# The first layer in two halves of 256 tokens, pairs of heads at a time

## What was changed

- The first layer's attention is done in 8 blocks instead of 4 groups: for each half of 256 tokens, the four groups of heads. A step of the loop (`v`, 16 of them) is a pair of heads in one half: two banks of scores by columns, 2 x 384 or 2 x 512 columns, one exponent.
- Row scores, the turned maxima, the latent keys and the turned values take places in turn in one ring of PSUM banks 0 and 1, in the order that `ring_events` lists.
- The gate, output projection, norms and feed-forward are done for each half. Those of the first half up to its first feed-forward norm stand between the steps of the second half's attention, its feed-forward behind the last step. The second half's norms and feed-forward stand between the rounds -4 to 0 of the second layer's pipeline. They use banks 7 (first half) and 2 and 3 (second half); the second layer's scores therefore use one slot (banks 0 and 1) in its first two rounds, and each piece there waits until the piece before has been read.
- Roots are taken by logarithm and exponential throughout, without the table loads for the square root. The dummy matmuls between the layers are gone.
- The masked keys are made by VectorE alone (before: VectorE for the first group, then ScalarE and GpSimd). GpSimd takes the latent scores ahead of the splits of weights.
- The queries and keys of the second layer lie in one tile per half, and two buffers moved.

```diff
+PAIRS0 = 2 * BLOCKS0
+RING0 = 6
+LAG0 = 2
+
+
+UNITS0 = (((0, 0), (1, 0), (1, 1)), ((2, 0), (2, 1), (3, 0), (3, 1)))
+WIDTH0 = (384, 512)
+PLACES0 = (((0, 0, 0, 0), (0, 1, 128, 1), (1, 1, 256, 0)), ((2, 2, 0, 0), (2, 3, 128, 1), (3, 3, 256, 0), (1, 2, 384, 1)))
+
...
+def ring_events():
+
+    out = [("rows", 0, u) for u in range(3)] + [("keys", 0, 0), ("turn", 0, 0)]
+    for v in range(PAIRS0):
+        b, odd = divmod(v, 2)
+        if v % 4 == 2 and v >= 6:
+            out.append(("take", (v - 6) // 4, 0))
+        if b + 1 < BLOCKS0:
+            units = len(UNITS0[(b + 1) // NG])
+            out += [("rows", b + 1, u) for u in (range(3) if odd == 0 else range(3, units))]
+            if odd:
+                out.append(("turn", b + 1, 0))
+    return tuple(out + [("take", 3, 0)])
+
+
+EVENTS0 = ring_events()
+PLACE0 = {e: n for n, e in enumerate(EVENTS0)}
+TAKEN0 = tuple(sum(e[0] != "turn" for e in EVENTS0[:n]) for n in range(len(EVENTS0) + 1))
+
+PAIRS = H // 2
...
         def slot1(i):

-            return 2 * (i % 2)
+            return 2 * ((i + 1) % 2) if i >= FIRST1[2] else 0
...
-            mask_keys(1)
-            mask_keys(2)
-            for k in range(QKV_CHUNKS):
-                split_chunk(k)
             pool.wait_ge(lmx_ready, 1)
             pool.tensor_tensor(lpf, lpf, lat_bc(lmx), ALU.subtract).then_inc(ls_ready, 1)
-            mask_keys(3)
+            split_chunk(0)
             pool.wait_ge(lsum_ready, 1)
             pool.tensor_tensor(lpf, lpf, lat_bc(lsum), ALU.mult).then_inc(lp_ready, 1)
             ternary(0)
             ternary(1)
             rope_tables()
...
+            def clear_values(n):
+                pool.memset(v1[:, half(n), :, 0, HD1:HD1 + 1], 1.0)
+                pool.memset(v1[:, half(n), :, 1, HD1:HD1 + 1], 0.0).then_inc(v1_ones, 1)
+
...
+            for v in range(PAIRS0):
+                b, odd = divmod(v, 2)
+                n = b // NG
+                act.wait_ge(sc0, v + 1)
+                if v >= RING0:
+                    act.wait_ge(pv0, v - RING0 + 1)
+                act.activation(p0[v % RING0][:, 0:2 * WIDTH0[n]].rearrange("p (h s) -> p h s", h=2),
+                               ps[:, cols0_bank(v):cols0_bank(v) + 2, 0:WIDTH0[n]], ACT.Exp, scale=SCALE0).then_inc(e0, 1)
...
+                if v == 11:
+                    gate_exp(0)
+                if v == 12:
+                    copy_mix(0)
+                if v == 13:
+                    root(1, half(0))
+                if v == 14:
+                    root(2, half(0))
+            high_rows(0, 0)
+            relu_pair(0, 0)
+            take_values0(3)
+            relu_pair(0, 1)
...
+            root(3, half(0))
+            copy_mix(1)
+            root(4, half(0))
+            high_rows(0, 1)
...
             for s in range(-FILL - 1, ROUNDS):
                 now, rows, turn, new, ahead = (round_at(s, k) for k in range(5))
+                if s == -3:
+                    root(6, half(1))
+                if s == -2:
+                    relu_pair(1, 0)
+                    relu_pair(1, 1)
+                if s == 0:
...
                 for r in rows:
                     take_beside(r, 0)
                     exponents(r, 0)
+                if s == -4:
+                    root(5, half(1))
+                if s == -3:
+                    high_rows(1, 0)
+                if s == -2:
+                    root(7, half(1))
+                if s == -1:
+                    root(8, half(1))
...
+            def ring_wait(e):
+
+                if e >= 2:
+                    kind, b, u = EVENTS0[e - 2]
+                    if kind == "turn":
+                        pe.wait_ge(nmT0_ready, b + 1)
...
-                        pe.wait_ge(km_dve, G0)
+                        pe.wait_ge(mx0_done, TAKEN0[e - 1])
...
+            def turn_max0(b):
+                e, (n, g) = PLACE0["turn", b, 0], divmod(b, NG)
+                pe.wait_ge(mx0_done, TAKEN0[e])
+                ring_wait(e)
+                dst = ps[64:64 + G0, ring_bank(e), 0:P].bitcast(BF16)
+                for t in range(HT):
+                    last = pe.transpose(dst[:, t * P:(t + 1) * P], mxb[:, g, HT * n + t, :], ident_b)
                 last.then_inc(nmT0_ps, 1)

...
+            for v in range(PAIRS0):
+                b, odd = divmod(v, 2)
+                units = range(len(UNITS0[(b + 1) // NG])) if b + 1 < BLOCKS0 else ()
+                if v % 4 == 2 and v >= 6:
+                    turn_values0((v - 6) // 4)
+                cols0(v)
...
+                for u in units:
+                    if (u < 2 and odd == 0) or (u == 3 and odd):
+                        rows0(b + 1, u)
+                if v == 13:
+                    project_mix(0)
+                if v >= LAG0:
+                    values0(v - LAG0)
+                for u in units:
+                    if u == 2 and odd == 0:
+                        rows0(b + 1, u)
+                if odd and b + 1 < BLOCKS0:
+                    turn_max0(b + 1)
+                if v == LS_AT:
+                    latent_scores()
+                if v == GAM_AT:
...
+                if v == 12:
+                    turn_mix(0)
+            values0(PAIRS0 - 2)
+            turn_rows(0, 0)
+            values0(PAIRS0 - 1)
+            feed_up(0, 0)
+            feed_up(0, 1)
+            turn_values0(3)
+            feed_down(0)
+            turn_mix(1)
+            project_mix(1)
+            turn_rows(0, 1)
+
             pe.wait_ge(split, QKV_CHUNKS)
-            pe.wait_ge(xnT_ready, 3)
...
                     pe.wait_ge(lo1, i - 1)
+                elif i == FIRST1[2]:
+                    pe.wait_ge(xl_ready, 4)
                 elif i:
-                    pe.wait_ge(v1_lo, FILL)
+                    pe.wait_ge(lo1, i)
                 else:
                     pe.wait_ge(b_copied, 2 * FILL)
+                    pe.wait_ge(v1_lo, FILL)
                 if kind == DIAG:
...
+                if s == -2:
+                    feed_up(1, 0)
+                    feed_up(1, 1)
+                if s == 0:
+                    turn_rows(1, 1)
                 for r in new:
...
                         chunk_beside(s, 3)
+                if s == -3:
+                    turn_rows(1, 0)
+                if s == -2:
+                    feed_down(1)
                 if s == ROUNDS - 1:
...
+
+            def mask_keys(g):
+                dve.wait_ge(loaded["qkv"], all_of["qkv"])
+                if g:
+                    dve.wait_ge(q0_la, 2 * g)
+                else:
+                    dve.wait_ge(q0_lo, 2)
+                for hh in range(G0):
+                    dst, src, m = masked_keys(G0 * g + hh)
+                    dve.tensor_scalar(dst, src, m, None, ALU.mult).then_inc(km_done, 1)
...
+            for v in range(PAIRS0):
+                b, odd = divmod(v, 2)
+                units = range(len(UNITS0[(b + 1) // NG])) if b + 1 < BLOCKS0 else ()
+                if v % 4 == 2 and v >= 6:
+                    take_group((v - 6) // 4)
+                for u in units:
+                    if (u < 2 and odd == 0) or (u == 3 and odd):
+                        max0(b + 1, u)
+                if v == 10:
+                    gate_in(0)
+                for u in units:
+                    if u == 2 and odd == 0:
+                        max0(b + 1, u)
+                if v == 0:
                     latent_in()
                     latent_maxima()
...
+                    mask_keys(3)
...
+                if v == 11:
+                    gate_out(0)
+                if v == 13:
+                    stats_of_y(0, chain_bank(0, "y"))
+                if v == 14:
+                    update_rows(0, chain_bank(0, "y"))
+                if v == 15:
+                    norm_rows(0)
+            rest_rows(0, 0)
+            feed_parts(0, 0)
+            feed_parts(0, 1)
+            take_group(3)
             gate_in(1)
             gate_out(1)
...
+            stats_of_y(1, chain_bank(0, "y2"))
+            update_rows(1, chain_bank(0, "y2"))
+            norm_rows(1)
+            rest_rows(0, 1)
+            stats_of_y(2, chain_bank(1, "y"))
...
+                if s == -3:
+                    norm_rows(2)
+                if s == -2:
+                    feed_parts(1, 0)
+                    feed_parts(1, 1)
+                if s == -1:
+                    update_rows(3, chain_bank(1, "y2"))
+                if s == 0:
+                    rest_rows(1, 1)
...
+                    update_rows(2, chain_bank(1, "y"))
+                if s == -3:
+                    rest_rows(1, 0)
+                if s == -2:
+                    stats_of_y(3, chain_bank(1, "y2"))
+                if s == -1:
+                    norm_rows(3)
                 for r in ahead:
```

More of the change, by code:

```diff
@@ L40 @@
 OW0 = HD0 + 1
[L41 to L50, removed]
 HT = T // 2
 HS = S // 2
+BLOCKS0 = 2 * NG
+PAIRS0 = 2 * BLOCKS0
[20 more added lines that the diff above has]
+PAIRS = H // 2
 QUADS = PAIRS // 2
```

(71 more changed lines are left out.)

686 lines of the change are left out of this document (275 added, 411 removed).

## The program it belongs to

```python
x = L0_attn_x
x = x + layernorm(L0_attn(layernorm(x)))     # 16 heads of 8, window of 128 keys; latent attention; gate; out_w
x = x + layernorm(L0_ffn(layernorm(x)))      # 128 -> 512 (relu) -> 128, weights quantised to -1, 0, 1
x = x + layernorm(L1_attn(layernorm(x)))     # 16 heads of 64, causal, RMS norm and rotation of q and k
x = x + layernorm(L1_ffn(layernorm(x)))      # 8 experts of 512, softmax router, the top two combined
# L0_attn: allowed = (dist > 0) & (dist <= 128), so a query needs the keys of its own 128-token tile
#   and of the one before
# local = softmax(q k^T * scale + mask) v;  remote = softmax(rq rk^T * lscale + mask) rv @ rout_w
# gate  = sigmoid(local @ gl_w + remote @ gr_w)
# out   = (gate * local + (1 - gate) * remote) @ out_w
```

## Baseline

| | before |
|---|---|
| time, median of 3 runs | 302.76 us (301.27 to 303.37) |
| the profiled execution: time, and span of its slowest core | 302.14 us, 300.3 us |
| spans of the 8 cores | 297.0 to 300.3 us |
| mean granted TensorE clock, over cores | 0.951 to 0.966 |
| busy in the span: TensorE, VectorE, ScalarE, GpSimd | 84%, 68%, 59%, 57% |
| the first layer's attention, first exponent to last values | ends at 75.5 us |
| first projection of the second layer | starts at 104.14 us |
| ScalarE table loads between the two | 1.28 us at 81.65 and 1.28 us at 101.70 |

### One profiled run, no edit

The page is one execution under the profiler, slowest core; times in us unless marked ns, Lnnn a source line. Parts: engine busy times, 40 slices in busy tenths (PEclk is TensorE's granted clock), DMA queues, the critical chain, the costliest instruction groups (busy, mean ns, idle before and its releaser), DMA issues. The chain is left out here.

```text
span 300.3 us, 7157 instructions; the slowest of 8 cores (297.0 to 300.3 us)
## 1 busy us (share of the span) xinstructions
PE 251.1 (84%) x2831; PEld 184.6 (61%) x2831; DVE 203.7 (68%) x485; ACT 177.3 (59%) x334; POOL 170.9 (57%) x156
## 2 busy tenths in 40 slices
PE   6899873999788755877978877979899999999982
PEld 2355552666335243656756654759798787999981
DVE  5466382427677763889996899755966984668553
ACT  3458924355323374888974796765837568666660
POOL 2244069970000089999999849586702754656662
PEclk9799997799999996999995999999999999999998
DMA  5999842017000000000000001556300000000000
GB/s 146 256 174 172 215 146 72 2 25 118 0 0 2 0 1 3 0 2 0 3 2 0 2 2 54 169 179 173 134 2 3 0 2 3 2 0 3 20 0 19
DMA packets 7489, 15.84 MB, mean 53 GB/s; under 512 B 2048, under 2 KB 4256, under 8 KB 7200
## 3 DMA queue, kind: packets, MB, share of 16 engines
q1 hardware_dynamic: 6320, 10.95, 12.4%
q0 software_dynamic: 432, 3.93, 8.1%
q10 hardware_dynamic: 704, 0.50, 0.7%
HBM read 19.05 MB, written 0.26 MB: 64 GB/s over the span
## 5 line engine op out<-in xcount | busy, mean ns | idle before, releaser
L783 PE MATMUL ps<-region 64*128 64x256 bf16 (+7 forms) x524 | 55.3, 268 | 9.9 <-DVE mxw L1627 5.8
L496 POOL TENSOR_TENSOR region<-stage,region 128x512 bf16<-128x512 f32 x32 | 37.2, 1165 | 36.2 <-ACT region L759 36.0
L783 PE MATMUL ps<-masks_b,ident_b 128*128 128x128 bf16 (+2 forms) x258 | 46.9, 289 | 5.1 <-DVE mv L1354 2.6
L783 PE MATMUL ps<-xh,gu_b 128*128 128x256 bf16 x384 | 48.1, 273 | 0.8 <-DVE stage L1831 0.6
L783 PEld LDWEIGHTS ps<-region 64*128 64x128 bf16 (+3 forms) x524 | 30.4, 98 | 23.7 <-DVE mxw L1627 8.0
L783 PEld LDWEIGHTS ps<-xh,gu_b 128*128 128x128 bf16 x384 | 35.9, 98 | 5.9 <-DVE stage L1831 2.4
L1831 DVE TENSOR_TENSOR stage<-region,ps 128x256 f32<-128x256 f32 x64 | 26.4, 418 | 19.5 <-ACT region L765 18.6
L783 PEld LDWEIGHTS ps<-masks_b,ident_b 128*128 128x128 bf16 x258 | 20.2, 100 | 25.5 <-issue 11.3
L765 ACT ACTIVATE region<-ps 128x256 f32<-128x256 f32 x64 | 24.2, 385 | 16.6 <-PE ps L783 16.2
L1428 DVE TENSOR_REDUCE mxb<-ps 128x2 bf16<-128x512 f32 (+1 forms) x28 | 18.3, 686 | 17.2 <-PE ps L783 16.9
L1627 DVE TENSOR_REDUCE mxw<-ps 128x2 bf16<-128x512 f32 (+3 forms) x32 | 25.7, 825 | 5.3 <-PE ps L783 5.1
(11 more groups left out here) (221 smaller groups left out, 505.5 us busy)
## 6 DMA issues: line engine op xcount, KB each, us to landing
gu_b<-in_gu POOLq DMA_DIRECT2D x1, 2048.0 KB, 23.7
first_w<-in_gu SPq DMA_DIRECT2D x4, 512.0 KB, 3.6
stage<-in_gu SPq DMA_DIRECT2D x4, 512.0 KB, 3.9
stage<-in_wqkv SPq DMA_DIRECT2D x2, 512.0 KB, 14.3
first_w<-in_down SPq DMA_DIRECT2D x2, 512.0 KB, 4.1
stage<-in_down SPq DMA_DIRECT2D x2, 512.0 KB, 3.8
down_b<-in_down POOLq DMA_DIRECT2D x1, 1024.0 KB, 9.4
wqkv_b<-in_wqkv POOLq DMA_DIRECT2D x1, 768.0 KB, 11.6
```

The source lines that it names most:

```text
L496: pool.tensor_tensor(h1[:, m % 4, 1, :], h1f[:, m % 4, :], h1[:, m % 4, 0, :], ALU.subtract)\
L783: return pe.matmul(o, l, r, start=start, stop=stop, skip_group_check=True)
```

## A guess before measuring

The prediction took a serial chain of 29.2 us between the layers as exposed time to shorten, and the second layer's opening as bound by GpSimd. Its sum was 302.8 - 14 - 4 + 3 + 4 = 292 us, range 284 to 301.

## Measured

Change in run time: +3.2%.

| | before | with the change |
|---|---|---|
| time, median | 302.63 us (301.27 to 303.37, 4 runs) | 312.19 us (311.85 to 312.92, 4 runs) |
| ratio, 95% interval | | 1.0324 [1.0283, 1.0366] |
| profiled execution: time, span of its slowest core | 302.14 us, 300.3 us | 312.92 us, 311.0 us |
| spans of the 8 cores | 297.0 to 300.3 us | 305.1 to 311.0 us |
| mean granted TensorE clock, over cores | 0.951 to 0.966 | 0.892 to 0.921 |

The kernel became 9.6 us slower. Every core of both kernels passes the same landmarks, so the span can be cut into stages and the stages compared. The landmarks are the first and the last exponent of the first layer's attention, and the copies, by ScalarE, of the raw query tile of rounds 0 and 4 of the second layer. Each figure is the median over the 8 cores of the profiled execution, in us; the last column is the difference of the two before it.

A forecast was written before the change was run, and what follows sets the result against it.

The forecast's parts named there:

- The bare chain between the layers: Between first layer's last weighted values and second layer's first projection: exposed serial chain falls from 29 to about 15 us, minus 14.
- The wait of 4.5 us behind the latent scores: First layer's attention: TensorE's one wait for latent scores that GpSimd took up only at 46.30 goes, minus 4 us.
- Blocks, ring and the engines' extra work in the attention: Attention: eight blocks, not four groups, wait for row maxima through a two-bank ring; VectorE also has gate, norms, masks: plus 3.
- The opening of the second layer, bound by GpSimd: Second layer's opening: ScalarE's or VectorE's waits for the second half's chain lengthen it; with the shared PSUM slot, plus 4 us.
- The single PSUM slot: Second layer's opening: four pieces share one PSUM slot, counted within the plus 4 us, with no size of its own.
- The strongest way to the other side, 307 us: Attention and opening: chain's in-order waits stall all engines, clock falls to 0.68; 12 and 10 us more; slower had chance 0.11.

## Review

### Why the prediction was wrong

The forecast was 292 us and faster; measured were 312.2 us, 3.2% slower. The main cause is that the second half's chain (residual, two norms, feed-forward) stands between the opening rounds of the second layer: that stage took 48.6 us in place of 30.8, and 31.5 with the chain left out. Step by step:

- **The bare chain between the layers shrinks from 29 to 15 us: minus 14.** This came true, in its parts as well. From last values to first projection it took 14.7 us: 5.3 for the first half's feed-forward, 4.3 for the second half's gate and 5.1 for the second norm, where 5, 4 and 5.5 were forecast. The median tail fell by 13.9 us.
- **The wait of 4.5 us behind the latent scores goes: minus 4. Blocks, ring and the engines' extra work in the attention: plus 3.** The wait went, but the attention became 4.9 us longer in place of 1 shorter. Both terms were too small. The wait took 5.7 us on the median core, and 4.5 was the figure of one core. With the first half's chain taken out of the attention, that stage took 50.7 us, 1.2 longer than before the change. By these figures the new form costs about 7 us and the chain inside it 3.7, together nearly 11 where the prediction had 3; this is an estimate that takes the whole wait as gained.
- **The opening of the second layer, bound by GpSimd, takes up the second half's chain for plus 4.** This is the step that failed. It cost 17.8 us (30.8 to 48.6 on the median core). The prediction took GpSimd's full occupation, 9.62 of 10 us, to mean that the other engines had room, and they had, by busy time. But this was a pipeline three rounds deep that was just being filled, in which GpSimd waits for tiles from TensorE through ScalarE and VectorE. A chain of dependent steps put in order on three queues holds up the tiles that stand behind it: GpSimd was then busy for 8.08, 7.57, 6.03 and 4.95 us of every 10. The single PSUM slot, which was counted in this term too, is the smaller part: with two slots again, and the chain ahead of the layer, the kernel took 2.9 us less.
- **The strongest way to the other side, 307 us, named this mechanism** (the chain's waits, in order, stall all engines, and the clock falls), with 10 us more for the opening and 12 for the attention before the 4 us of the wait are taken off. Measured were 17.8 more in the opening and 4.9 in the attention: the mechanism was the right one, its place mostly the opening. A chance of 0.11 was far too low for something that could be read from the order of the instructions.

Two stages that the prediction left out moved a little: the start, 0.7 us longer, and the stage behind round 4, 1.5 us shorter.

With the second half's chain left out the opening took 31.5 us, and the kernel 296.0, in one run. With it run bare, ahead of the second layer, the opening took 31.8 us but the tail 15.7 us more, and the kernel 311.9: as slow as with the change. The interleaving meant to hide 16 us and cost 17 to 18. A part of that is a matter of where TensorE's steps stand: with three of its four steps moved one or two places later, and no work changed, the opening took 42.3 us, and the kernel 306.6 on a chip where the kernel before took 304.1, a ratio of 1.011 in place of 1.032. With the change, TensorE waited 11.1 us in this stage, on the slowest core, for VectorE's steps of the chain. Of the opening's loss 11.5 us stayed with the later places; they were not taken apart.

The Trainium skill says the rule in "PSUM — Partial Sum Buffer", section "Engine vs sequencer instructions": matmuls start and complete in program order, and the queues of the other three compute engines are first in, first out. The trace agrees: the query projection of round 1, whose operands had been there since 97.4 and whose bank was free from 101.35 on, when VectorE had read the tile before, started at 108.51, behind two waits of 3.29 and 1.92 us that were not its own (1.6 us of the first lay after 101.35).

The clock is a second, smaller cause. It stood at 0.50 from 90 to 110 us and below 0.8 until 140. With 47 dummy matmuls put back it was at 0.83 to 1.00 from 90 to 120 us and the kernel took 4.2 us less. On one core of that kernel the mean clock in the opening was 0.92, above the 0.89 of the kernel before, and the opening still took 44.4 us in place of 30.8, so the clock cannot be the main cause. A part of what the later places gained is clock as well: on the one core where it stayed at 0.68 the opening took 44.1 us, on the others, at 0.81 to 0.87, 41.8 to 42.5.

VectorE's steps of the chain were also slower in this place than bare: beside a busy GpSimd two normalised tiles took 1.24 us in place of 0.60, and a subtraction of 128x256 1.15 us in place of 0.42; in all 3.8 us over six steps. Whether the opening lost these 3.8 us was not tested.

Halving a chain does not halve its time either. Bare and ahead of the layer, the second half's chain took 15.4 us from its first statistics to the first projection (96.34 to 111.69). The same steps for all 512 tokens took 21.3 us in the kernel before, up to 104.14 and from this row on:

```profile
82.88 0.89 DVE L1351 BATCH_NORM_STATS2 bst<-ps 128x6 f32<-128x128 f32 x4 [2.58 <-PE ps L783]
```

VectorE's subtraction of the means, f32 from SBUF, takes 0.43 us for 128x256 and 0.69 us for 128x512, so two halves cost 0.86 where the whole cost 0.69. The Trainium skill, "VectorE: DVE Perf Modes", section "The TRN2 errata — SBUF-src ops pay a fixed extra latency per instruction", gives a measured fixed part of about 150 cycles at 0.96 GHz; worked out from the page, an estimate of 0.42 and 0.69 us for these two sizes. The trace agrees to 0.01 us.

### What to carry to other kernels

Before a dependent chain is put between the rounds of a pipeline, ask for each of its steps what stands behind it on the same queue and whether its input is there when the queue comes to it; idle shares do not tell this, and here the rounds that filled the pipeline had the least slack. Run the chain bare as a control: if that costs no more, the interleaving hides nothing, and the steps may belong in later places. Where a half's chain stood between the steps of a long stage that was already running, as in the second half's attention here, it did pay: 3.7 us spent, 9.3 saved. Before a falling clock is called the cause, compare cores or kernels that differ in it: here the slow stage kept three quarters of its loss at a clock as high as before.

### What the runs showed of the hardware that was not expected

The tail between the layers took 17.5 us with its mean clock at 0.67 to 0.76, by core, and 17.4 us with the clock raised to 0.90 to 1.00: TensorE's short matmuls in a chain over three engines do not set its length. The dummy matmuls, 47 of them over this and the next stage, did not cost more than they brought: the waits for the normalised rows shrank from 5.6 to 4.3 us in the same view. The same VectorE subtraction of 128x256 took 0.42 us beside an idle GpSimd and 1.15 us beside a busy one. Why the stage behind round 4 is 1.5 us shorter with the change was not followed up.
